# Where the last four queries are projected, in a kernel of two attentions and a feed-forward layer

## The chip, the core and the metric

The kernel runs on one core of a Trainium2 chip. Its time is the device time of one execution in microseconds (us). Smaller is better.

The core has a matrix engine (TensorE, PE in the rows, its weight loads PEld), VectorE (DVE), ScalarE (ACT), GpSimd (POOL) and SyncE (SP), which issues most transfers. Each runs its own list of instructions in order, and they meet by semaphores: an instruction waits until a counter has reached a number. TensorE writes its results to eight banks of a memory of their own (bank0 to bank7), from which VectorE and ScalarE fetch them.

## What is computed

There are 16 batches of 128 rows by 256 columns, all in float32. Cut to what matters here:

```python
# first attention (x): 16 heads of 16 columns, over the batch's 128 context rows
Q = layernorm(x) @ Wq
K, V = ctx @ Wk_b[bucket], ctx @ Wv_b[bucket]        # weights chosen row by row among 8
x = x + tanh(g_xattn) * (softmax(mask(Q K^T / 4)) V @ Wo + bo)
# second block (y) on y = layernorm(x)
# (rows chosen by a router's top 128, which here are all of the batch's rows, in the order of their scores)
h = rmsnorm(y, g1)
q, k, v = split(h @ W_qkv.T)
x_attn = softmax(causal(q k^T / 4)) v @ W_out.T
h2 = rmsnorm(y + x_attn, g2)
x_ff = silu(h2 @ W1.T) * (h2 @ W2.T) @ W3.T
x = x + tanh(g_ffn) * (y + x_attn + x_ff)
```

The change touches Q alone: for each batch b, the normalised rows are transposed and multiplied by Wq.

## The kernel before

**The stages.** First the context rows are sorted by bucket, and their keys and values are projected tile by tile; in between, the whole first attention of batch 0 is done. Then comes the **query phase**. For b = 1 to 15, `turn_xn(b)` transposes the normalised rows of batch b on TensorE into bank 6 or 7 in turn, `copy_xn(b)` on ScalarE fetches them to `xn_t`, `project_q(b)` multiplies them by Wq (8 matmul records of 128x128), and `copy_q(b)` on ScalarE puts the query into `q_all` (named `wkv_sb` in the rows, whose memory it uses). TensorE's order is: transposes of b + 1, projection of b. ScalarE's is: copy of the transposes b + 1, copy of the query b. The transposes of b wait until the copy of the transposes b - 2 is done, as both use one bank. After query 8, the keys of batch 1, which a transfer gathers, are transposed. Queries 14 and 15 are only transposed in this phase, not projected. At its end stand the masks (`shutx`, `closed_b`) and the first scores of batch 1.

**The steps.** `step(n)` does at the same time the first attention of batch n ("x" in the names), the second attention of batch n - 1 ("y") and the feed-forward layer of batch n - 2. Steps 1 and 2 are written out, steps 3 to 14 are a loop of pairs, and four more follow. The order of each engine's work within a step is the order in which the code is written. TensorE's order in step 1, where no feed-forward layer runs yet, is:

1. queries and keys of batch 0's second attention (`wqkv_sb`), into bank 4 (`sy[0]`);
2. the transposes of the maxima of batch 1's scores ("turned maxima", `turn_max`), which VectorE must first reduce and split into terms;
3. the transpose of the router's scores, batch 1's scores once more the other way round, and from these the maxima are subtracted; ScalarE's exponentials follow;
4. the masks and the scores of the second attention, then batch 1's values weighed, batch 0's values, batch 2's keys transposed;
5. **the projections of queries 14 and 15**, into `sx[1]` and `sx[2]`;
6. the output projection of batch 1, from which VectorE makes h, with GpSimd's power in between;
7. the turned maxima of the second attention, its second scores, and the subtraction;
8. the transposes of h, the values weighed, and the masks and first scores of batch 2 (`first_scores(1)`).

ScalarE's copies stand in the same way in a written order: in step 1, `copy_q(14)` and `copy_q(15)` follow the copy of batch 0's values.

**Counters that the change touches.** `qx_in_psum` counts projected queries, `qx_t_ready` those copied, `xn_t_ready` the copied transposes. SyncE waits for `qx_t_ready` before it moves a batch's query to its place of use. Since transposes and queries are copied in the order of the batches, a number of the counter stands for a batch.

The functions that the diff touches, and what calls them:

Of the kernel before, what the change touches and what calls it, by code (L numbers as in the profile page):

```python
# [20 lines left out]
ACT = mybir.ActivationFunctionType  # L21
# [36 lines left out]
QUERIES_FIRST = 8  # L58
QUERIES_LAST = range(B - 2, B)
BY_DVE = 4  # L60
# [36 lines left out]
def build(nc, x, ctx_in, ctx0_t, times, times_t, bucket, bucket_t, pad, pad_t, g_x, g_f, wq, wkv, wo, bo,  # L97
          w_router, wqkv_t, wout_t, g1, g2, w1t, w2t, w3t, out):
    stack = ExitStack()
    with stack:  # L100
# [173 lines left out]
        def up_bank(i, m):  # L274
            return sx[(TAIL_BANK if isinstance(m, int) and m >= B - 2 else UP_BANK)[i]]

        def home_q(b):
            if b in QUERIES_LAST:
                return sx[1 + QUERIES_LAST.index(b)]
            return sx[1] if b == 0 else sy[b % 2]  # L280
# [389 lines left out]
        def _(act):  # L670
# [23 lines left out]
            def copy_xn(b):  # L694
                act.wait_ge(xn_in_psum, b + 1)
                act.activation(xn_t[b % 2][:, :, :], three(banks[7 - b % 2]), ACT.Copy
                               ).then_inc(xn_t_ready, 1)

            def copy_q(b):
                act.wait_ge(qx_in_psum, b + 1)  # L700
                act.activation(qx_t[:, :, :] if b == 0 else q_all[:, b, :, :], three(home_q(b)), ACT.Copy
                               ).then_inc(qx_t_ready, 1)
# [58 lines left out]
            def step(n, p, full=False):  # L761
# [6 lines left out]
                if has.y:  # L768
                    act.wait_ge(qk_in_psum, n)
                    act.activation(qk_t[:, :, :], sy[0][:, :].rearrange("p (c m) -> p c m", c=C), ACT.Copy).then_inc(qk_t_ready, 1)  # L770
                if has.x:
                    act.wait_ge(maxx_in_psum, n + 1)
                    act.activation(maxx_t[:, :, :], turned_max(sy[3]), ACT.Copy).then_inc(maxx_t_ready, 1)
# [27 lines left out]
                if has.y:  # L801
                    act.wait_ge(reducedy, G * n - 1)
                    fill(sy[2], shuty_t[:, :], filledy2)
                    act.wait_ge(vy_in_psum, n)
                    act.activation(vy[:, :, 0:HD], sx[2][:, 0:D].rearrange("p (h d) -> p h d", h=H), ACT.Copy
                                   ).then_inc(vy_ready, 1)
                    if has.n == 1:
                        for b in QUERIES_LAST:
                            copy_q(b)
                    act.wait_ge(reducedy, G * n)  # L810
                    fill(sy[3], shuty_t[:, :], filledy2)
                    act.wait_ge(maxy_in_psum, n)
                    act.activation(maxy_t[:, :, :], turned_max(sx[2]), ACT.Copy).then_inc(maxy_t_ready, 1)
# [7 lines left out]
                if has.f and has.next:  # L821
                    act.wait_ge(hidden_ready, 3 * n - 4)
                    fill(sx[1], shut_now[p][:, 0, :], filledx1)
                    act.wait_ge(x1_ready, n + 1)
                    act.wait_ge(kx_t_ready, n + 2)
                    fill(sx[3], shut_now[p][:, 0, :], filledx1)
                    act.wait_ge(hidden_ready, 3 * n - 3)
                    fill(sx[2], shut_now[p][:, 0, :], filledx1)
                if has.x:
                    act.wait_ge(h_in_psum, n + 1)  # L830
                    act.activation(h_t[:, :, :], three(sy[3]), ACT.Copy).then_inc(h_t_ready, 1)
# [26 lines left out]
        def _(pe):  # L858
# [134 lines left out]
            def project_q(b):  # L993
                pe.wait_ge(xn_t_ready, b + 1)
                at_least(pe, qx_t_ready, b - 1)
                project(home_q(b), wq_sb, xn_t[b % 2]).then_inc(qx_in_psum, 1)

            def first_scores(n, filled):
# [7 lines left out]
                if filled:  # L1006
                    pe.wait_ge(filledx1, G * (n - 1))
                else:
                    at_least(pe, pvx_taken, n + 1)
                    for g in range(G):  # L1010
                        add_mask(sx[g], shutx_l[:, n + 1, :])
# [64 lines left out]
            def step(n, p, full=False):  # L1076
                has = Parts(n, full)
                if has.y:
# [3 lines left out]
                    at_least(pe, qx_t_ready, QUERIES_LAST[0] if has.n == 1 else 0)  # L1082
                    project(sy[0], wqkv_sb[:, :, 0:2 * D], h_t, clear=1).then_inc(qk_in_psum, 1)
                if has.x:
                    pe.wait_ge(maxx_ready, n + 1)
# [14 lines left out]
                if has.y:  # L1100
# [4 lines left out]
                    if has.f:  # L1105
                        pe.wait_ge(filledy1, 2 * n - 2)
                    else:
                        add_mask(sy[0], shuty_l[:, :])
                        add_mask(sy[2], shuty_l[:, :])
# [20 lines left out]
                if has.n == 1:  # L1130
                    project_q(QUERIES_LAST[0])
                    pe.wait_ge(vy_ready, 1)
                    project_q(QUERIES_LAST[1])
                if has.f:
# [6 lines left out]
                if has.y:  # L1141
                    pe.wait_ge(vy_ready, n)
                    pe.wait_ge(maxy_ready, n)
                    at_least(pe, qx_t_ready, B if has.n == 1 else 0)
                    turn_max(sx[2], maxy_terms).then_inc(maxy_in_psum, 1)
# [5 lines left out]
                if has.f:  # L1151
                    ff_up(2, n - 2)
                if has.x:
                    pe.wait_ge(h_ready, n + 1)
# [474 lines left out]
```

## Time and profile before

| | |
|---|---|
| three timed executions | 457.94, 459.45, 459.56 us (median 459.45) |
| the profiled execution, its own time | 458.69 us |
| its span in the trace | 456.9 us |
| TensorE busy | 430.0 us, 94% |
| VectorE busy | 334.9 us, 73% |
| ScalarE busy | 276.8 us, 61% |
| GpSimd busy | 184.7 us, 40% |
| the chain of waits that ended last | TensorE 80%, VectorE 6%, ScalarE 5%, issue 4%, DMA 3%, GpSimd 2% |

The span runs from the first recorded instruction to the last; the profiled execution takes 1.8 us more by its own time, and times are compared with times. "Busy" is a sum over instructions. Matmuls are pipelined and overlap at their ends, so the busy time of neighbouring records can be more than the time between their starts: a run of 8 records of a query's projection lasts 1.06 us in the timeline, but the next work starts 0.89 us after it did. The chain of waits goes back from the last instruction, at each step to what released it, or to the instruction ahead of it on its engine.

### The profile page before, as it was taken

Reading aid. Unit: us, or ns where it says so; the run is one execution under the profiler, and the core shown is the slowest. Engines: PE = TensorE matmul, PEld = TensorE weight load, DVE = VectorE, ACT = ScalarE, POOL = GpSimd, SP = SyncE. Lnnn points to the kernel's source line nnn. Section 1 sums busy time; section 2 is a strip of 40 time slices with the busy share of each in tenths; the row PEclk is TensorE's granted clock in tenths of the full one; section 3 lists DMA queues with packets and bytes.
Section 4 is the critical chain, followed back from the end, with each engine's and each line's share of the span. In section 5 each row is a group of like instructions: output and inputs, shape, how many; then the busy total and the mean of one; then the engine's idle time right before and its main releaser. Section 6 shows DMA issues by size and latency. Waiting matters only on the chain.

```text
span 456.9 us, 11780 instructions
## 1 busy us (share of the span) xinstructions
PE 430.0 (94%) x4153; PEld 324.9 (71%) x4153; DVE 334.9 (73%) x968; ACT 276.8 (61%) x587; POOL 184.7 (40%) x396
## 2 busy tenths in 40 slices
PE   2989999988899999999999999999999999999897
PEld 1445454975587878787878887878787787878576
DVE  6615578266787978787879787979797887878553
ACT  1033444556676777767677777676777677765231
POOL 6478607742533434243434343433343434320200
PEclk9999999999999999999999999999999999999999
DMA  6759973700001010101000000000010101000000
GB/s 199 252 162 361 255 240 117 241 24 13 24 13 48 3 48 1 46 9 37 23 23 23 23 23 23 23 23 26 20 34 11 34 11 46 0 14 1 12 1 24
DMA packets 18737, 28.73 MB, mean 63 GB/s; under 512 B 3310, under 2 KB 11032, under 8 KB 18712
## 3 DMA queue, kind: packets, MB, share of 16 engines
q1 hardware_dynamic: 15160, 21.18, 13.4%
q0 software_dynamic: 2256, 6.82, 5.7%
q10 hardware_dynamic: 1296, 0.41, 0.4%
q8 instruction: 15, 0.25, 0.2%
q14 instruction: 10, 0.08, 0.1%
HBM read 18.57 MB, written 7.86 MB: 58 GB/s over the span
## 4 chain that ended last, share of the span: by engine, by line
PE 80%; DVE 6%; ACT 5%; issue 4%; DMA 3%; POOL 2%; SPq 0%; POOLq 0%
PE bank L974 17%; PE bank L933 12%; PE bank L982 10%; PE bank L903 8%; PE bank L953 7%; PE bank L912 7%; PE bank L961 6%; PE bank L1125 3%; PE bank L869 3%; ACT bank L715 3%; PE bank L891 2%; DMA wkv_sb<-in_wkv 2%; PE bank L939 1%; DMA kv_raw<-kv_sorted,kv_index 1%; DVE shuty_t L1392 1%
## 5 line engine op out<-in xcount | busy, mean ns | idle before, releaser
L715 ACT ACTIVATE bank<-shut_now 128x512 f32<-128x512 bf16 x112 | 65.8, 600 | 56.2 <-DVE maxx_pad L1333 36.1
L974 PEld LDWEIGHTS bank<-tile_ctx,w_pad 128*128 128x128 f32 x704 | 82.2, 192 | 12.4 <-issue 7.2
L974 PE MATMUL bank<-tile_ctx,w_pad 128*128 128x128 f32 x704 | 89.5, 280 | 0.5 <-ACT tile_ctx L776 0.5
L1333 DVE TENSOR_REDUCE maxy_pad<-bank 128x4 f32<-128x512 f32 x64 | 39.8, 685 | 30.4 <-PE bank L933 30.4
L982 PE MATMUL bank<-w_pad,tile_ctx 128*128 128x256 f32 x192 | 51.3, 394 | 0.0
L1333 DVE TENSOR_REDUCE maxx_pad<-bank 128x4 f32<-128x512 f32 x64 | 41.0, 685 | 7.8 <-PE bank L933 6.9
L578 POOL TENSOR_TENSOR powy_out<-square,neg_half 128x2 f32<-128x2 f32 x16 | 11.5, 716 | 83.0 <-DVE square L1399 83.0
L903 PE MATMUL bank<-wkv_sb,tile_ctx_t 128*128 x88 | 41.7, 598 | 0.6 <-ACT tile_ctx_t L692 0.5
L982 PEld LDWEIGHTS bank<-w_pad,tile_ctx 128*128 128x128 f32 x192 | 34.2, 189 | 10.6 <-issue 7.1
L715 ACT ACTIVATE bank<-shuty_t 128x512 f32<-128x512 bf16 x64 | 38.0, 598 | 2.1 <-DVE maxy_pad L1333 1.7
L710 ACT ACTIVATE probsy<-bank 128x512 f32<-128x512 f32 x64 | 33.1, 602 | 6.7 <-PE bank L946 6.6
L568 POOL TENSOR_TENSOR split_held<-neg_half 1x1 f32<-1x1 f32 x64 | 14.9, 232 | 51.4 <-ACT kx_t L800 26.8
L710 ACT ACTIVATE probsx<-bank 128x512 f32<-128x512 f32 x64 | 32.8, 593 | 2.9 <-PE bank L946 2.9
L578 POOL TENSOR_TENSOR powh_out<-powh_in,neg_half 128x2 f32<-128x2 f32 x16 | 11.4, 710 | 50.8 <-DVE powh_in L1328 50.8
L912 PEld LDWEIGHTS bank<-h_t,wqkv_sb 128*128 128x128 f32 x256 | 31.0, 192 | 1.1 <-issue 0.3
L912 PE MATMUL bank<-h_t,wqkv_sb 128*128 128x128 f32 x256 | 31.3, 275 | 0.0
L1347 DVE STREAM_TRANSPOSE mixed_blocks<-bank 128x512 f32<-128x512 f32 x32 | 22.6, 705 | 8.8 <-PE bank L953 8.8
L1415 DVE SCALAR_TENSOR_TENSOR tile_ctx<-tile_ctx,bank 128x256 f32<-128x256 f32 x48 | 19.8, 413 | 8.4 <-ACT tile_ctx L723 8.4
L536 POOL DMA_INDIRECT tile_ctx<-in_ctx,tile_index x22 | 22.9, 1041 | 6.6 <-issue 6.0
L903 PEld LDWEIGHTS bank<-wkv_sb,tile_ctx_t 128*128 128x128 f32 x88 | 15.1, 190 | 12.4 <-issue 12.3
L560 POOL TENSOR_TENSOR kv_held<-neg_half 1x1 f32<-1x1 f32 x16 | 3.0, 185 | 49.6 <-issue 49.5
L933 PE MATMUL bank<-ky_split,qk_t 32*128 32x256 f32 x256 | 18.3, 400 | 4.5 <-ACT bank L715 3.5
(214 smaller groups left out, 913.9 us busy)
## 6 DMA issues: line engine op xcount, KB each, us to landing
wkv_sb<-in_wkv SPq DMA_DIRECT2D x8, 512.0 KB, 10.3
kv_sorted<-probsy SPq DMA_DIRECT2D x12, 256.0 KB, 6.4
kv_sorted<-w_pad SPq DMA_DIRECT2D x10, 256.0 KB, 3.4
out<-tile_ctx SPq DMA_DIRECT2D x16, 128.0 KB, 1.7
qx_t<-wkv_sb SPq DMA_DIRECT2D x15, 128.0 KB, 2.0
x_all<-in_x SPq DMA_DIRECT2D x3, 512.0 KB, 8.3
time_rows<-in_times SPq DMA_DIRECT2D x1, 960.0 KB, 5.5
wqkv_sb<-in_wqkv_t SPq DMA_DIRECT2D x1, 768.0 KB, 9.6
```

The lines of the kernel that those rows point to most:

```text
L536: pool.indirect_dma_start(out=tile_ctx[:, i, :], out_offset=None, in_=ctx_in, in_offset=bass.IndirectOffsetOnAxis(ap=tile_index[:, i:i + 1 ...
L578: pool.tensor_tensor(dst[:, :], src, neg_half[:, :], ALU.pow).then_inc(done, 1)
L710: act.activation(probs[:, g, :, :], side[g][:, :].rearrange("p (c m) -> p c m", c=C), ACT.Exp, scale=SCALE).then_inc(done, 1)
L715: act.activation(bk[:, :].rearrange("p (c m) -> p c m", c=C), mask.unsqueeze(1).to_broadcast([P, C, P]), ACT.Copy, scale=NEG).then_inc(don ...
L903: ins = pe.matmul(banks[6 - i % 2][:, :], tile_ctx_t[i % 2][:, k, :], wkv_sb[:, k, bass.ds(expert, 1), :].rearrange("p a n -> p (a n)"), s ...
L912: ins = pe.matmul(dst[:, m * P:(m + 1) * P], w[:, k, m * P:(m + 1) * P], act_t[:, k, :], start=(k == 0 and m < clear), stop=(k == KC - 1), ...
L933: ins = pe.matmul(side[g][:, k * 2 * P:(k + 1) * 2 * P].rearrange("p (e m) -> p e m", e=2), a[rows, k, :], b[rows, k, :, :], start=False, ...
L953: ins = pe.matmul(bk[SLOT * g:SLOT * g + SLOT, c * P:(c + 1) * P], v[:, (H // KC) * (c // 2) + 2 * g + c % 2, :], probs[:, g, c, :], start ...
L961: ins = pe.matmul(dst, attn_t[:, k, :], w[:, k, :], start=(clear and k == 0), stop=(k == KC - 1), skip_group_check=True)
L974: ins = pe.matmul(bk[:, j * P:(j + 1) * P], w[:, k, c * P:(c + 1) * P], h2_t[:, k, :], start=(j + k == 0), stop=(k == KC - 1), skip_group_ ...
L982: ins = pe.matmul(sy[1][:, 0:D], hidden[:, n * P:(n + 1) * P], w3_pad[:, n, :], start=(i + j == 0), stop=(i == 2 and j == 1), skip_group_c ...
L1333: ins = dve.tensor_reduce(pad[:, :, g, 0], side[g][:, :].rearrange("p (c m) -> p c m", c=C), AX.X, ALU.max)
```

## The change

`QUERIES_LAST` is now batches 12 to 15, not 14 and 15. All fifteen are transposed in the query phase as before, but only queries 1 to 11 are projected there. In step 1, query 12 is projected ahead of the turned maxima (item 2 above), queries 14 and 15 where they were, and query 13 after the subtraction of the second attention, ahead of the transposes of h (item 8). ScalarE's copies stand at the matching places: query 12 between the copy of the step's queries and keys and that of the maxima, query 13 between the exponentials of the second attention and the copy of h.

The transposes of batches 12 and 13 no longer go to `xn_t`, which only holds two, but to memory of `tile_ctx` (`late`). `turn_of` gives a batch's turn in the new order 12, 14, 15, 13, for the counters. There are two new places where TensorE waits for copied queries: ahead of step 1's own masks of the second attention (query 12's copy, as it shares `sy[2]`), and ahead of the masks of batch 2's scores (all sixteen).

```diff
-QUERIES_LAST = range(B - 2, B)
+QUERIES_LAST = range(B - 4, B)
+        def turn_of(b):
+            return QUERIES_LAST[(0, 3, 1, 2)[QUERIES_LAST.index(b)]] if b in QUERIES_LAST else b
+
+        def home_xn(b):
+            if b in QUERIES_LAST[0:2]:
+                return late[:, (b - QUERIES_LAST[0]) * D:(b - QUERIES_LAST[0] + 1) * D].rearrange("p (k m) -> p k m", k=KC)
+            return xn_t[b % 2][:, :, :]
+
         def home_q(b):
             if b in QUERIES_LAST:
-                return sx[1 + QUERIES_LAST.index(b)]
+                return (sy[2], sx[1], sx[1], sx[2])[QUERIES_LAST.index(b)]
...
                     act.activation(qk_t[:, :, :], sy[0][:, :].rearrange("p (c m) -> p c m", c=C), ACT.Copy).then_inc(qk_t_ready, 1)
+                if has.n == 1:
+                    copy_q(QUERIES_LAST[0])
                 if has.x:
                     act.wait_ge(maxx_in_psum, n + 1)
...
-                        for b in QUERIES_LAST:
+                        for b in QUERIES_LAST[2:4]:
                             copy_q(b)
...
+                if has.n == 1:
+                    copy_q(QUERIES_LAST[1])
                 if has.x:
                     act.wait_ge(h_in_psum, n + 1)
...
             def project_q(b):
-                pe.wait_ge(xn_t_ready, b + 1)
-                at_least(pe, qx_t_ready, b - 1)
-                project(home_q(b), wq_sb, xn_t[b % 2]).then_inc(qx_in_psum, 1)
+                pe.wait_ge(xn_t_ready, B if b in QUERIES_LAST else b + 1)
+                at_least(pe, qx_t_ready, turn_of(b) - 1)
+                project(home_q(b), wq_sb, home_xn(b)).then_inc(qx_in_psum, 1)
...
                     at_least(pe, pvx_taken, n + 1)
+                    at_least(pe, qx_t_ready, B if n == 1 else 0)
                     for g in range(G):
                         add_mask(sx[g], shutx_l[:, n + 1, :])
...
                     project(sy[0], wqkv_sb[:, :, 0:2 * D], h_t, clear=1).then_inc(qk_in_psum, 1)
+                if has.n == 1:
+                    project_q(QUERIES_LAST[0])
                 if has.x:
                     pe.wait_ge(maxx_ready, n + 1)
...
                     else:
+                        pe.wait_ge(qx_t_ready, QUERIES_LAST[0] + 1)
                         add_mask(sy[0], shuty_l[:, :])
...
                 if has.n == 1:
-                    project_q(QUERIES_LAST[0])
+                    pe.wait_ge(probsx_ready, G * n + G)
+                    project_q(QUERIES_LAST[2])
                     pe.wait_ge(vy_ready, 1)
-                    project_q(QUERIES_LAST[1])
+                    project_q(QUERIES_LAST[3])
...
-                    at_least(pe, qx_t_ready, B if has.n == 1 else 0)
+                    at_least(pe, qx_t_ready, B - 1 if has.n == 1 else 0)
...
                     ff_up(2, n - 2)
+                if has.n == 1:
+                    project_q(QUERIES_LAST[1])
                 if has.x:
                     pe.wait_ge(h_ready, n + 1)
```

How the instructions stand, first on TensorE at the end of the query phase and the start of step 1, before. `xn_all` is the transposes' input, `xn_t` with `wq_sb` a query's projection, `h_t` with `wqkv_sb` the queries and keys of the second attention, `maxx_pad` the turned maxima. The rows begin with the transposes of batch 13, then come query 12, the transposes of batch 14, query 13, the transposes of batch 15 and the masks. A float32 matmul is one row's unit here and two records in the trace.

```order
L891 MATMUL bank<-ident,xn_all 128x128 x2
L912 MATMUL bank<-xn_t,wq_sb 128x128 x4
L891 MATMUL bank<-ident,xn_all 128x128 x2
L912 MATMUL bank<-xn_t,wq_sb 128x128 x4
L891 MATMUL bank<-ident,xn_all 128x128 x2
L925 MATMUL bank<-shutx,closed_b 128x512 x4
L933 MATMUL bank<-kx_split,qx_t 128x256 x8
L912 MATMUL bank<-h_t,wqkv_sb 128x128 x8
L939 MATMUL bank<-ident_b,maxx_pad 128x128 x4
L1090 MATMUL bank<-ident,score 128x128
```

The same place now, from the projection of query 11 on (`tile_ctx` with `wq_sb` is the projection of query 12):

```order
L924 MATMUL bank<-xn_t,wq_sb 128x128 x4
L903 MATMUL bank<-ident,xn_all 128x128 x6
L937 MATMUL bank<-shutx,closed_b 128x512 x4
L945 MATMUL bank<-kx_split,qx_t 128x256 x8
L924 MATMUL bank<-h_t,wqkv_sb 128x128 x8
L924 MATMUL bank<-tile_ctx,wq_sb 128x128 x4
L951 MATMUL bank<-ident_b,maxx_pad 128x128 x4
L1105 MATMUL bank<-ident,score 128x128
```

Two projections are gone from between the transposes, so that the six matmuls of the last three transposed batches stand in a row, and one projection stands ahead of the turned maxima.

TensorE in the second half of step 1, before, from the output projection of batch 1 to the masks of batch 2:

```order
L961 MATMUL bank<-wo_sb,attnx_t 128x256 x2
L939 MATMUL bank<-ident_b,maxy_pad 128x128 x4
L933 MATMUL bank<-qy_split,qk_t 128x256 x8
L946 MATMUL bank<-maxy_t,minus_rows 128x512 x4
L891 MATMUL bank<-ident,h 128x128 x2
L953 MATMUL bank<-probsy,vy 32x128 x16
L925 MATMUL bank<-shutx,closed_b 128x512 x4
```

and now:

```order
L973 MATMUL bank<-wo_sb,attnx_t 128x256 x2
L951 MATMUL bank<-ident_b,maxy_pad 128x128 x4
L945 MATMUL bank<-qy_split,qk_t 128x256 x8
L958 MATMUL bank<-maxy_t,minus_rows 128x512 x4
L924 MATMUL bank<-tile_ctx,wq_sb 128x128 x4
L903 MATMUL bank<-ident,h 128x128 x2
L965 MATMUL bank<-probsy,vy 32x128 x16
L937 MATMUL bank<-shutx,closed_b 128x512 x4
```

The projection of query 13 stands between the subtraction of the second attention's maxima and the transposes of h.

## Rows read from the trace of the kernel before

**Rows 1.** The page: busy time and share of the span by engine.

```profile
PE 430.0 (94%) x4153; PEld 324.9 (71%) x4153; DVE 334.9 (73%) x968; ACT 276.8 (61%) x587; POOL 184.7 (40%) x396
```

**Rows 2.** Windows by stage: length, busy us and instructions by engine, granted clock, DMA.

```profile
89.60:95.80 6.20, 6.18 (x55) 6.14 (x56) 2.85 (x4) 3.60 (x12) 5.27 (x12) 1.00 0.18 59
188.20:210.00 21.80, 21.47 (x241) 17.32 (x238) 18.26 (x51) 15.94 (x33) 8.50 (x20) 1.00 0.08 24
```

**Rows 3.** Chain of waits, end of the query phase: start us, us, what.

```profile
94.72 0.89 PE bank L912 x8
95.61 0.22 PE bank L891 x2
95.83 0.86 PE bank L925 x4
```

**Rows 4.** Timeline of TensorE, start of step 1: start, us, instruction, [idle before <-releaser].

```profile
97.70 2.05 PE L912 MATMUL bank<-h_t,wqkv_sb 128*128 128x128 f32 x16
100.83 0.40 PE L939 MATMUL bank<-ident_b,maxx_pad 128*128 128x128 bf16 x4 [1.07 <-DVE maxx_pad L1339]
...
102.84 0.39 PE L946 MATMUL bank<-maxx_t,minus_rows 32*128 32x512 bf16 x4
```

**Rows 5.** Timeline of TensorE, end of step 1 and start of step 2.

```profile
112.92 0.39 PE L946 MATMUL bank<-maxy_t,minus_rows 32*128 32x512 bf16 x4
114.64 0.44 PE L891 MATMUL bank<-ident,h 128*128 128x128 f32 x2 [1.33 <-DVE h L1375]
...
116.48 1.04 PE L925 MATMUL bank<-shutx,closed_b 128*128 128x512 bf16 x4
...
119.52 1.95 PE L912 MATMUL bank<-h_t,wqkv_sb 128*128 128x128 f32 x16
```

**Rows 6.** Timeline of TensorE, query phase, from query 11's projection on.

```profile
92.33 1.06 PE L912 MATMUL bank<-xn_t,wq_sb 128*128 128x128 f32 x8
93.23 0.38 PE L891 MATMUL bank<-ident,xn_all 128*128 128x128 f32 x2
...
95.67 1.03 PE L925 MATMUL bank<-shutx,closed_b 128*128 128x512 bf16 x4
```

**Rows 7.** Timeline of ScalarE, query phase: transposes 12, query 11, transposes 13.

```profile
92.60 0.38 ACT L696 ACTIVATE xn_t<-bank 128x256 f32<-128x256 f32 x1
...
93.43 0.39 ACT L701 ACTIVATE wkv_sb<-bank 128x256 f32<-128x256 f32 x1 [0.45 <-PE bank L912]
93.71 0.38 ACT L696 ACTIVATE xn_t<-bank 128x256 f32<-128x256 f32 x1
```

**Rows 8.** Timeline of TensorE and ScalarE, middle of step 1.

```profile
107.88 0.38 PE L919 MATMUL bank<-ident,kv_raw 128*128 128x128 f32 x2
...
109.10 0.38 ACT L805 ACTIVATE vy<-bank 128x256 f32<-128x256 f32 x1
...
109.53 1.16 PE L912 MATMUL bank<-xn_t,wq_sb 128*128 128x128 f32 x8 [0.37 <-ACT vy L805]
```

**Rows 9.** Timeline of VectorE, last prepare and first reduction of step 1.

```profile
91.28 2.85 DVE L1507 TENSOR_SCALAR w_pad<-w_pad,g_col 128x768 f32<-128x768 f32 x4 [8.34 <-DMA w_pad<-in_w3t]
97.84 2.48 DVE L1333 TENSOR_REDUCE maxx_pad<-bank 128x4 f32<-128x512 f32 x4 [3.70 <-PE bank L933]
```

**Rows 10.** Timeline of GpSimd: the gather of batch 2's keys and values.

```profile
94.34 1.06 POOL L549 DMA_INDIRECT kv_raw<-kv_sorted,kv_index  x1 [0.15 <-issue]
```

**Rows 11.** Timeline of ScalarE, start of step 1.

```profile
100.89 0.58 ACT L770 ACTIVATE qk_t<-bank 128x512 f32<-128x512 f32 x1
101.37 0.59 ACT L773 ACTIVATE maxx_t<-bank 128x512 bf16<-128x512 bf16 x1
```

**Rows 12.** Timeline of ScalarE, end of step 1: the copy of h.

```profile
115.28 0.41 ACT L831 ACTIVATE h_t<-bank 128x256 f32<-128x256 f32 x1
```

More of the change, by code:

```diff
@@ L695, in copy_xn @@
                 act.wait_ge(xn_in_psum, b + 1)
-                act.activation(xn_t[b % 2][:, :, :], three(banks[7 - b % 2]), ACT.Copy
+                act.activation(home_xn(b), three(banks[7 - b % 2]), ACT.Copy
                                ).then_inc(xn_t_ready, 1)
             def copy_q(b):
-                act.wait_ge(qx_in_psum, b + 1)
+                act.wait_ge(qx_in_psum, turn_of(b) + 1)
                 act.activation(qx_t[:, :, :] if b == 0 else q_all[:, b, :, :], three(home_q(b)), ACT.Copy
```

## Prediction

> **What bounds the kernel now.** I read the busy shares first. TensorE is busy for 94% of the span and the next engine, VectorE, for 73% [rows 1]; both are averages over stages with different limits, so they say only where to look. The windows by stage say more [rows 2]: in 89.6 to 95.8, the second half of the preparation of the queries, TensorE is busy for 6.18 of 6.20 us; in 188.2 to 210, a step of the loop, for 21.47 of 21.80. The granted clock is 1.00 of the 2.4 GHz level in both. Then the chain of waits, around the place that changes [rows 3]: it runs through TensorE alone there, in a pattern that repeats for each query, 0.89 us of projection and 0.22 us of the next query's transposes, until the masks of batch 1's scores begin (95.83 in the chain, 95.67 in the timeline, whose starts I use from here on). So a projection taken out of that phase is time taken from the path, as far as no one else is late. Last I looked for TensorE's idle time in step 1, since that is where the change puts the work: 1.07 us ahead of the turned maxima, ended by VectorE [rows 4], and 1.33 us ahead of the transposes of h, ended by VectorE as well [rows 5].
>
> **What is removed from the query phase.** Before, 13 queries (1 to 13) are projected there; after, 11. The two removed cost 8 matmul records each, 0.89 us as the chain counts them, so 2 x 0.89 = 1.78 us leaves TensorE's queue. That is the upper end of what the phase can give. What is late next is ScalarE: all 15 transposes stay, their results go through two banks in turn, and the transposes of a query wait until the copy of the query two before is done. I follow it with the times of this execution, in which nothing changes up to query 11.
> - Query 11 is projected from 92.33, and the transposes of query 13 start at 93.23 [rows 6]. ScalarE copies the projection at 93.43 and the transposed query 13 at 93.71, for 0.38 us, to 94.09 [rows 7].
> - The transposes of query 14 can follow directly, at 93.45: they want the copy of query 12, done at 92.60 + 0.38 = 92.98 [rows 7].
> - The transposes of query 15 want the copy of query 13: done at 94.09. The nearest row of a TensorE instruction that waits for a ScalarE copy has that copy at 109.10 for 0.38 us and the matmul at 109.53, 0.05 us later [rows 8]. So they start at 94.14, not at 93.67 as they would without the wait.
> - They last 0.22 us, and the masks start at 94.36. Before, they started at 95.67 [rows 6]. The saving is 95.67 - 94.36 = 1.31 us; 0.47 of the 1.78 us turn into a new wait for ScalarE.
> A restart after idle time costs a little: transposes after a wait last 0.44 us in the record at 114.64, against 0.38 in the run without a break [rows 5, 6]. That may take 0.06 off, so 1.25 to 1.31; I take 1.3.
>
> At this place a page of the Trainium skill would have it a little worse. The rows show consecutive ScalarE copies starting 0.28 us apart (93.43 and 93.71) though each lasts 0.38: they overlap [rows 7]. Advanced Engine Details and Errata, section The Read-Write Bubble, says that on ScalarE and VectorE the memory latency shows as a bubble because instructions are not pipelined with each other. By that rule the copy of query 13 would start after the one before has ended, 0.10 us later, and the saving would be 1.21; by the rows it is 1.31. I go by the rows, which here disagree with the rule.
>
> **The start of step 1.** For the shift to survive, everything that the first scores and step 1 want must already be there 1.3 us earlier. The last prepare of VectorE in this stretch starts at 91.28 and takes 2.85, so VectorE is free at 94.13 and waits 3.70 us for the scores [rows 9]. The gather of batch 2's keys and values is issued by GpSimd at 94.34, after work that the change leaves alone, and TensorE wants it at 107.88, over 10 us later [rows 8, 10]. The copy of query 11, which step 1's first projection now waits for (before: that of query 13), is at 93.43 [rows 7], that projection at 97.70 [rows 4]. So from 95.67 on all engines move together by 1.3 us. In what follows I keep the old clock readings.
>
> **Query 12, ahead of the turned maxima.** Eight records, 0.89 us. The projection before it starts at 97.70 and has 16 records, 16/8 x 0.89 = 1.78, so it ends at 99.48; the turned maxima start at 100.83, when VectorE has split them [rows 4, 9]. The gap between is 1.35 us and query 12 ends at 100.37, 0.46 before. Cost on TensorE: nothing; without that cover, 0.89. Both ends of the gap come from VectorE's reductions of scores that TensorE itself produced, so the gap moves with the shift. The copy on ScalarE stands between the copy of the step's queries and keys (100.89) and that of the maxima (101.37) [rows 11]. It has its input at 100.37 + 0.2, before ScalarE comes to it, so it holds nothing up by waiting; it pushes the maxima's copy by 0.28, or 0.38 at the most. Behind the maxima's copy stand the exponentials, but they wait for TensorE's subtraction anyway, which starts at 102.84 [rows 4]. The maxima's copy ended at 101.37 + 0.59 = 101.96 and now ends at 102.24 to 102.34, still half a us early. Cost: nothing. GpSimd's splits of queries and keys hang on the copy at 100.89, which is ahead of the new one. The new wait ahead of the masks of the second attention asks for a copy that is then done for over 1 us.
>
> **Queries 14 and 15** take the places that 14 and 15 had: no difference beyond an already met wait.
>
> **Query 13, ahead of the transposes of h.** The last matmuls before it start at 112.92 and are over 0.39 later, at 113.31; the transposes of h start at 114.64 [rows 5]. That is 1.33 us; 0.89 fits and leaves 0.44. VectorE's path to h does not touch the query. Cost: nothing; uncovered, 0.89. On ScalarE the copy comes between the four exponentials and the copy of h at 115.28 [rows 12], which is pushed to 115.56 and ends by 116.0; its reader, the projection of step 2, starts at 119.52 [rows 5], so 3.5 us are spare. The new wait is the one ahead of batch 2's scores: TensorE holds the masks, the scores, the output projection and step 2 behind it. The query's copy runs from 115.28 to 115.66, and TensorE gets to the masks at 116.48 [rows 5], 0.8 us later. Cost: nothing. SyncE's transfer of batch 3's query now waits for all sixteen copies, but it also waits for the subtraction of step 2, which is later than 119.52.
>
> **Sum.** -1.78 (two projections) + 0.47 (new wait for ScalarE) + 0 + 0 = -1.31, rounded -1.3 us. The profiled execution took 458.69 us with a span of 456.9, so it would take 457.4. The median of the runs shown is 459.45, 0.76 more than the profiled one, as executions of one kernel differ by 1.6 us (457.94 to 459.56). Against the median I forecast 459.45 - 1.3 = 458.1 us, 0.3% less. Nothing multiplies it: step 1 is passed once, and the later steps, of 21.8 us [rows 2], keep their instructions and their order.
>
> **Rivals.**
> - More is saved: the copies don't hold the transposes, because the wait is shorter than I built it, and all of the 1.78 comes out: 457.7. For it speaks that the wait is only 0.47 us long and rests on overlaps of a few tenths; against it, that the copy of query 13 can't start before its transposes and the copy ahead are over.
> - Nothing is saved: something that doesn't depend on TensorE's query phase sets step 1, and the time freed becomes idle: 459.4. The candidates are VectorE's prepares and the gather; the rows give them 3.7 and over 10 us. The nearest thing to support is that TensorE is idle in step 1 at all, but each of its idle times there is ended by work that starts from its own results.
> - Slower: the cover is gone. Both inserted projections end on the path, since the idle times ahead of the maxima and of h are not free when the queue gets there (TensorE's records overlap at their ends, so that what the profile calls idle can be shorter for an instruction that is put there). The price is 2 x 0.89 = 1.78 against a gain of 1.31: +0.47, so 459.9. It decides once more than 1.31 of the 1.78 us is uncovered. Against it: the gaps are 1.35 (1.07 of it idle by the profile) and 1.33 us for 0.89 us of work each.
>
> **How the numbers follow.** Chances: my forecast 0.75, all of 1.78 saved 0.08, nothing saved 0.12, slower 0.05. About 0.5%, 2.3 us, is what a measurement of this kernel can tell from no change, and no case reaches it by itself; only the scatter of 1.6 us among executions on top of a case with a gain can. So same 0.86, faster 0.11, slower 0.03. The range goes from 456.6 (1.78 saved, and some 1.1 of the scatter) to 459.7 (nothing saved or the cover partly gone).
>
> **What would show it.** In the changed kernel the masks of batch 1's scores start 1.25 to 1.31 us earlier than 95.67 relative to the start of query 11's projection, with a wait of 0.4 to 0.5 us ahead of the last query's transposes that is ended by a copy of ScalarE. The idle time ahead of the turned maxima shrinks from 1.07 to about 0.2 to 0.5, that ahead of the transposes of h from 1.33 to about 0.4, and both are still ended by VectorE. Step 1 from its first scores to those of batch 2 lasts 116.48 - 95.67 = 20.81 us as before, and the loop's steps keep 21.8. I am wrong if batch 2's scores wait for a query's copy, if the maxima's subtraction waits for ScalarE, or if step 1 grows by what the query phase loses.

## The result: 0.3 to 0.4% less time

The changed kernel takes 458.15 us (median, 457.04 to 459.51), the kernel before 459.76 (457.94 to 461.80). The ratio is 0.9958 with a 95% interval of 0.9944 to 0.9972. Two later sets of runs of the same changed kernel gave 0.9968 (0.9949 to 0.9986) and 0.9972 (0.9954 to 0.9990). The three average 0.9966, 1.6 us less. The forecast was 458.1 us, 1.3 us less than the median it started from. That 458.15 came so close is in part luck: the forecast started from the median of three executions, 459.45, and the 20 of this set have 459.76; the profiled stretches below show a gain of 1.19 us. Two executions of the kernel before, 626.87 and 2421.63 us long in the set of e7 and e8, were slow ones and are left out of that set's ratios. The profiled execution took 457.04 us with a span of 455.3, 1.6 us shorter than the one shown of before.

The page after. The busy times answer to [rows 1]; the work is the same, and so is the number of matmul records. (A projection's float32 matmul is two records, as said above; a transpose is one, x2 for the two of a batch.)

```profile
span 455.3 us, 11781 instructions
PE 429.8 (94%) x4153; PEld 324.8 (71%) x4153; DVE 335.0 (74%) x968; ACT 276.7 (61%) x587; POOL 184.3 (40%) x396
PEclk9999999999999999999999999999999999999999
```

Since each execution starts its query phase at another moment (more on that below), I cut both traces at three marks: the start of the transposes of batch 1's keys, after query 8; the first masks of batch 1, where the query phase ends; the first masks of batch 2, where step 1 ends. The windows of the changed kernel, with the columns of [rows 2]:

```profile
89.24:94.10 4.86, 4.46 (x39) 4.22 (x39) 2.88 (x4) 2.91 (x9) 4.20 (x11) 1.00 0.17 56
94.10:114.91 20.81, 18.61 (x216) 13.48 (x214) 13.53 (x35) 12.74 (x27) 7.57 (x20) 1.00 0.07 20
```

and the same two stretches of the kernel before:

```profile
89.62:95.67 6.05, 6.05 (x55) 6.04 (x55) 2.85 (x4) 3.45 (x12) 5.25 (x12) 1.00 0.18 59
95.67:116.48 20.81, 16.62 (x199) 11.62 (x197) 13.55 (x35) 12.45 (x26) 6.68 (x19) 1.00 0.07 20
```

That is nearly the whole story. The end of the query phase went from 6.05 to 4.86 us, 1.19 less. Step 1 lasts 20.81 us in both, with TensorE busy for 18.61 us of it and not 16.62: the two projections went into time that was idle. After the third mark, before needs 456.9 - 116.48 = 340.42 us, the changed kernel 455.3 - 114.91 = 340.39. The remaining 0.4 us by which the spans differ lies ahead of the first mark (89.62 and 89.24), where both kernels do the same work and where executions of one program differ by more than that (see e2).

TensorE at the end of the query phase, answering to [rows 6]:

```profile
91.95 1.06 PE L924 MATMUL bank<-xn_t,wq_sb 128*128 128x128 f32 x8
92.85 0.60 PE L903 MATMUL bank<-ident,xn_all 128*128 128x128 f32 x4
93.85 0.41 PE L903 MATMUL bank<-ident,xn_all 128*128 128x128 f32 x2 [0.40 <-ACT tile_ctx L704]
94.10 1.03 PE L937 MATMUL bank<-shutx,closed_b 128*128 128x512 bf16 x4
```

The first row is query 11's projection, the second the transposes of batches 13 and 14 in one run. Then TensorE waits 0.40 us for ScalarE's copy of the transposed batch 13 (now in `tile_ctx`), before it may use that bank again for batch 15. The chain of waits, which ran through TensorE alone here [rows 3], now makes a detour over ScalarE:

```profile
93.02 0.02 issue
93.05 0.38 ACT wkv_sb L709
93.43 0.28 ACT tile_ctx L704
93.71 0.14 issue
93.85 0.41 PE bank L903 x2
94.26 0.86 PE bank L937 x4
```

In step 1 the two inserted projections stand where they were meant to, with what is left of the idle time behind them [rows 4, 5]:

```profile
98.02 1.06 PE L924 MATMUL bank<-tile_ctx,wq_sb 128*128 128x128 f32 x8
99.26 0.40 PE L951 MATMUL bank<-ident_b,maxx_pad 128*128 128x128 bf16 x4 [0.18 <-DVE maxx_pad L1358]
...
111.66 1.16 PE L924 MATMUL bank<-tile_ctx,wq_sb 128*128 128x128 f32 x8
113.06 0.44 PE L903 MATMUL bank<-ident,h 128*128 128x128 f32 x2 [0.24 <-DVE h L1394]
```

The idle time ahead of the turned maxima sank from 1.07 to 0.18 us, that ahead of the transposes of h from 1.33 to 0.24, and VectorE still ends both.

### The profile page after: what moved, and what is told of

Same layout as the page of the kernel before. It is cut to its first block, busy times and chain, and to the rows that moved or that the text cites. A ratio compares the mean times of both kernels' runs of the same rounds, so it can differ in the third digit from the quotient of the medians.

```text
span 455.3 us, 11781 instructions
## 1 busy us (share of the span) xinstructions
PE 429.8 (94%) x4153; PEld 324.8 (71%) x4153; DVE 335.0 (74%) x968; ACT 276.7 (61%) x587; POOL 184.3 (40%) x396
## 4 chain that ended last, share of the span: by engine, by line
PE 80%; DVE 6%; ACT 5%; issue 4%; DMA 3%; POOL 2%; SPq 0%; POOLq 0%
PE bank L986 18%; PE bank L945 12%; PE bank L994 10%; PE bank L915 8%; PE bank L965 7%; PE bank L924 6%; PE bank L973 6%; PE bank L1141 3%; PE bank L881 3%; ACT bank L723 3%; PE bank L903 2%; DMA wkv_sb<-in_wkv 2%; PE bank L951 1%; DMA kv_raw<-kv_sorted,kv_index 1%; DVE shuty_t L1411 1%
```

## The experiments

They came in four sets, each timed beside executions of the kernel before on the same chip (e1 to e4; e5 and e6; e7 and e8; e9 and e10). For each, the table has the three stretches of its one profiled execution in us. Where a program was profiled again they repeat to a few hundredths of a us, the last one to 0.1, while timed runs of one program spread over up to 6 us (458.36 to 464.52 for the kernel before in the last set).

| kernel | keys' transposes to masks | step 1 | masks of batch 2 to the end | timed ratio to before (95%) |
|---|---|---|---|---|
| before | 6.05 | 20.81 | 340.42 | |
| e1, before again | 6.06 | 20.80 | 340.33 | 1.0002 (0.9981 to 1.0022) |
| changed | 4.86 | 20.81 | 340.39 | 0.9958 (0.9944 to 0.9972) |
| e2, changed again | 4.86 | 20.81 | 340.42 | 0.9968 (0.9949 to 0.9986) |
| e9, changed once more | 4.86 | 20.81 | 340.40 | 0.9972 (0.9954 to 0.9990) |
| e3, one query moved | 5.10 | 20.81 | 340.39 | 0.9992 (0.9971 to 1.0014) |
| e4, changed with a third bank | 4.26 | 20.80 | 340.34 | 0.9954 (0.9937 to 0.9971) |
| e5, both new projections twice | 5.00 | 20.81 | 340.41 | 0.9969 (0.9948 to 0.9991) |
| e6, e4 and query 11 to step 2 | 3.41 | 20.81 | 340.43 | 0.9935 (0.9912 to 0.9958) |
| e7, e6 and query 10 to step 1 | 2.64 | 20.80 | 340.35 | 0.9913 (0.9880 to 0.9947) |
| e10, e7 again | 2.64 | 20.82 | 340.45 | 0.9925 (0.9902 to 0.9948) |
| e8, e7 and query 9 to step 1 | 2.18 | 20.87 | 340.40 | 0.9910 (0.9875 to 0.9945) |

### Does it gain more than the trace shows? (e1, e2, e9)

The timed gain, 1.9 us by the ratio, was more than the 1.19 us of the marks, which would be a ratio of 0.9974.

> The kernel before once more under another name, to see how far two medians of the same program stand apart. Every theory: ratio 1.000, with an interval of about 0.002 to each side. If the ratio leaves 0.998 to 1.002, the difference between the 1.2 us that the two traces show and the 1.9 us of the timed runs is scatter.

> The changed kernel once more. Theory T (the gain is only what the query phase gives up, 1.19 us as the trace shows): ratio 0.9974, and from the first masks of batch 1 to those of batch 2 again 20.81 us. Rival R (something beyond the query phase gains another 0.7 us in most executions, which the profiled one does not show): ratio 0.996 or less again.

> The changed kernel a third time. The two timed ratios so far are 0.9958 and 0.9968, and 1.19 us of the trace would be 0.9974. If only the query phase gains, this one lies around 0.9974 with the scatter of 0.002; a third one at 0.9965 or below would mean that something beyond it gains in most executions.

The kernel before against itself gave 1.0002, so the comparison isn't tilted. The changed kernel gave 0.9968, close to the rival's bound, and 0.9972, close to the trace's 0.9974. Only the first of its three intervals leaves 0.9974 out, by 0.0002, and the average of 0.9966, with about 0.001 to each side, holds it. The traces of all three profiled executions have the same stretches. So no trace shows a gain beyond the query phase.

The timed runs do show one difference that the profiles don't have. In the set of e2, 12 of the 35 executions of the kernel before ran at a mean granted clock of 0.996, with a median of 461.56 us; the other 23, at 0.999 or 1.000 (1.000 is the 2.4 GHz level throughout), have 459.31. Over all the compared executions of the kernel before that have a clock on record, 29 of 83 lie at 0.993 to 0.996. So do 2 of the 12 of e1 and 7 of the 12 of e3, which moves one query. None does of the 95 executions of the kernels that move two or more, the 44 of the changed kernel among them. Without these executions the medians of before and changed differ by 0.65 us in the set of e2 and by 0.48 in that of e9, less than the marks' 1.19, so in these sets all that the timing had beyond it comes with them. No profile caught one (every kernel's profiled execution has 0.999 or 1.000), so in which stretch the clock is lower, and why two moved projections go with its absence, stays open.

Another part of the scatter is seen when the traces are compared at their start. The first projections of the context wait for the weights. First the changed kernel's profiled execution of 457.04 us, then that of e2, 459.63 us:

```profile
9.21 10.24 PE L881 MATMUL bank<-wkv_sb,tile_ctx 128*128 128x512 f32 x20 [4.85 <-DMA wkv_sb<-in_wkv]
```

```profile
9.30 11.63 PE L881 MATMUL bank<-wkv_sb,tile_ctx 128*128 128x512 f32 x20 [4.87 <-DMA wkv_sb<-in_wkv]
```

The same 20 records take 1.4 us longer, at a granted clock of 1.00 in both. In e2 the masks of batch 1 start at 96.67 and not at 94.10; the rest of these 2.6 us is spread over the preparation behind. A comparison by span of two single profiles would have found the change slower.

### One query instead of two (e3)

The edit, cut to two of its places; the remark is not in the code:

```diff
-QUERIES_LAST = range(B - 4, B)
+QUERIES_LAST = range(B - 3, B)
...
-                if has.n == 1:
-                    project_q(QUERIES_LAST[1])       # ahead of the transposes of h
```

> One part of the change alone: only query 13 leaves the query phase, for the place ahead of the turned maxima. Theory T (the copies of ScalarE hold the last transposes once two projections are gone): with one projection gone nothing waits, so the query phase is shorter by the full 0.89 us and the second removal is worth only 0.30; from the start of query 11's projection to the masks of batch 1 it takes 2.45 us (before 3.34, changed kernel 2.15). Rival (each removal is worth half of 1.19, as the wait is spread over both): 2.75 us. Time: 0.9 us under before by T, 0.6 by the rival; the trace tells them apart, not the timing.

From the start of query 11's projection to the masks it takes 95.20 - 92.76 = 2.44 us. The whole 0.89 us of the one removed projection came out, with no wait:

```profile
92.76 1.06 PE L922 MATMUL bank<-xn_t,wq_sb 128*128 128x128 f32 x8
93.65 0.38 PE L901 MATMUL bank<-ident,xn_all 128*128 128x128 f32 x2
93.87 1.06 PE L922 MATMUL bank<-xn_t,wq_sb 128*128 128x128 f32 x8
94.77 0.60 PE L901 MATMUL bank<-ident,xn_all 128*128 128x128 f32 x4
95.20 1.03 PE L935 MATMUL bank<-shutx,closed_b 128*128 128x512 bf16 x4
```

The second removal is then worth 2.44 - 2.15 = 0.29 us. The wait for ScalarE belongs to it alone. (The table has 0.95 for the first. The stretch begins with the keys' transposes, and the next work starts 0.22 us after them where they follow without idle time, as here and in e6, but 0.27 where they waited, as in before and the changed kernel.) The timed ratio, 0.9992, can't tell 0.9 us from nothing.

### A third bank for the last transposes (e4)

```diff
+        def home_turn(b):
+            return banks[4] if b == B - 1 else banks[7 - b % 2]
...
-                at_least(pe, xn_t_ready, b - 1)
+                if b == B - 1:
+                    pe.wait_ge(qx_t_ready, QUERIES_LAST[0] - 1)
+                else:
+                    at_least(pe, xn_t_ready, b - 1)
...
                     at_least(pe, qx_t_ready, QUERIES_LAST[0] if has.n == 1 else 0)
+                    at_least(pe, xn_t_ready, B if has.n == 1 else 0)
```

> The changed kernel with the transposes of the last query in a third bank (bank4, which query 10 has left), so that they wait for no copy of transposes. Theory T: the wait of 0.40 us ahead of them goes, and the masks start 1.56 us after the start of query 11's projection (1.78 less than before: 0.89 for the projection and 3 x 0.22 for transposes make 1.55), 0.59 us earlier than in the changed kernel; step 1 stays at 20.81 us; 1.8 us under before. Rival (the wait only moves: the copies of ScalarE that still follow, or GpSimd's gather, which starts at 93.95, or the last prepare of VectorE, which ends at 93.75, hold step 1): the masks start earlier but step 1 grows by as much, and the time is that of the changed kernel.

The wait is gone, the six matmuls run without a break, and the masks start 1.55 us after query 11's projection:

```profile
93.31 1.06 PE L927 MATMUL bank<-xn_t,wq_sb 128*128 128x128 f32 x8
94.20 0.82 PE L906 MATMUL bank<-ident,xn_all 128*128 128x128 f32 x6
94.86 1.03 PE L940 MATMUL bank<-shutx,closed_b 128*128 128x512 bf16 x4
```

Step 1 keeps its 20.80 us. So the wait was for the bank, it cost 0.60 us (4.86 to 4.26), and nothing behind it holds step 1 when it goes. (The profile counts 0.40 us of idle time from the end of the record ahead. By starts the wait was 93.85 - 92.85 - 0.44 = 0.56, and the masks followed 0.25 and not 0.22 later.)

### How much do the idle times cover? (e5)

```diff
             def project_q(b):
...
+                if b in QUERIES_LAST[0:2]:
+                    project(home_q(b), wq_sb, home_xn(b))
                 project(home_q(b), wq_sb, home_xn(b)).then_inc(qx_in_psum, 1)
```

> The changed kernel with the projections of query 12 and of query 13 each done twice at their places in step 1 (the second pass writes the same values into the same bank), which measures how much cover is left there. Theory T (each projection is hidden by a wait for VectorE with little to spare): after query 12 there are 99.26 - (98.02 + 0.89) = 0.35 us left, after query 13 113.06 - (111.66 + 0.89) = 0.51; so the second passes cost 0.54 and 0.38 us, step 1 lasts 21.73 us against 20.81, and the gain over before sinks from 1.2 to 0.3 us. Rival A (the waits are much longer in truth, since VectorE follows TensorE): step 1 stays at 20.8. Rival B (nothing is hidden even now, the price is paid elsewhere): 22.6.

My theory fell here, rival A came out: step 1 stays at 20.81 us with two more projections in it. The timeline of TensorE shows where they went:

```profile
98.40 1.95 PE L924 MATMUL bank<-tile_ctx,wq_sb 128*128 128x128 f32 x16
100.18 0.39 PE L951 MATMUL bank<-ident_b,maxx_pad 128*128 128x128 bf16 x4
100.43 0.32 PE L1107 MATMUL bank<-ident,score 128*128 128x128 f32 x1
...
112.04 2.05 PE L924 MATMUL bank<-tile_ctx,wq_sb 128*128 128x128 f32 x16
113.93 0.38 PE L903 MATMUL bank<-ident,h 128*128 128x128 f32 x2
114.27 1.08 PE L965 MATMUL bank<-probsy,vy 128*32 128x128 f32 x32
```

The turned maxima did start late, 5.70 us after the masks (100.18 - 94.48), where the changed kernel has 5.16 (99.26 - 94.10), by the 0.54 I had worked out. But the next instruction on TensorE, the transpose of the router's scores, waits for VectorE anyway. In the changed kernel it stood like this, with an idle time of its own:

```profile
100.05 0.32 PE L1105 MATMUL bank<-ident,score 128*128 128x128 f32 x1 [0.39 <-DVE score L1400]
...
113.89 1.08 PE L965 MATMUL bank<-probsy,vy 128*32 128x128 f32 x32 [0.39 <-ACT probsy L718]
```

It starts 5.95 us after the masks in both kernels (100.05 - 94.10 and 100.43 - 94.48). The copy of the turned maxima is needed only by the subtraction, later still. In the same way the transposes of h are 0.49 late, and the matmul behind them, which waits for ScalarE's exponentials, starts 19.79 us after the masks in both. The cover of an inserted instruction is thus all idle time up to the first instruction whose own wait sets what follows, and not the first gap alone. Counted by starts in the changed kernel, the place ahead of the maxima has 0.35 us left in the first gap (99.26 - 98.02 - 0.89) and, as the four small matmuls take 0.25, 100.05 - 99.26 - 0.25 = 0.54 in the second: 0.89 together, and a second projection is 0.89 long. The kernel did lose 0.14 us in the query phase of its one profile (5.00 and not 4.86), in the masks' start after the last transposes, 0.39 instead of 0.25 us. The profile gives no releaser for it ("issue" ahead of the weight load), and I don't know its cause.

### Further on the same way (e6, e7, e10, e8)

The edits, cut to where the work is placed; the remarks are not in the code:

```diff
# e6, on e4: query 11 in step 2, the last two transposes in the banks of queries 9 and 10
-            return banks[4] if b == B - 1 else banks[7 - b % 2]
+            return banks[4] if b == B - 1 else banks[5] if b == B - 2 else banks[7 - b % 2]
...
                     project(sy[0], wqkv_sb[:, :, 0:2 * D], h_t, clear=1).then_inc(qk_in_psum, 1)
                 if has.n == 1:
                     project_q(QUERIES_LAST[1])
+                if has.n == 2:
+                    project_q(QUERIES_LAST[0])       # into sy[3]; copied behind the maxima
# e7, on e6: ahead of step 1's turned maxima
                     project_q(12)
+                    project_q(10)                    # into sy[3]; copied behind the maxima
# e8, on e7: ahead of the transposes of h
                     project_q(13)
+                    project_q(9)                     # into sx[2]
```

> A further step on e4: query 11 leaves the query phase too, for step 2, between that step's queries and keys and its turned maxima; the transposes of batches 14 and 15 use the banks that queries 9 and 10 have left. Theory T: from the start of query 10's projection to the masks of batch 1 it takes 0.89 + 4 x 0.22 = 1.77 us (before 4.45), so 2.67 less; step 1 stays at 20.81. In step 2 the gap before the turned maxima is from 117.94 + 1.78 = 119.72 to 120.62, 0.90 us for a projection of 0.89: from the first masks of batch 2 to the turned maxima of step 2 5.72 to 5.80 us (changed kernel 5.71). Sum -2.6 us against before, ratio 0.9943. Rival (a gap that is only just long enough is not free, or the copy of the query holds the masks behind it): that stretch grows to over 6.2 us and the time is that of e4. Rival 2 (the scores of batch 1 come too early for VectorE's last prepare, which ended at 93.75 in the changed kernel): VectorE reduces them late and step 1 grows.

From query 10's projection to the masks it takes 93.36 - 91.50 = 1.86 us (1.77 expected; eight transposes in a row take 0.24 each and not 0.22). Step 2's turned maxima start 119.89 - 114.17 = 5.72 us after the masks of batch 2, without idle time ahead of them: a gap of 0.90 took a projection of 0.89.

```profile
118.99 1.05 PE L929 MATMUL bank<-tile_ctx,wq_sb 128*128 128x128 f32 x8
119.89 0.40 PE L956 MATMUL bank<-ident_b,maxx_pad 128*128 128x128 bf16 x4
```

Neither rival came out: VectorE still waits 1.08 us for the first scores.

> e6 and one more: query 10 also leaves the query phase, for the place ahead of step 1's turned maxima, behind query 12 (two projections there, as in the doubled kernel, where the second cost nothing). Its copy stands behind that of the maxima. Theory T2 (what the cover ahead of the turned maxima can take is not the first idle time but what is left until the scores' transpose, so a second projection is free): from the start of query 9's projection to the masks of batch 1 0.9 + 5 x 0.24 = 2.1 us, step 1 stays at 20.81, ratio 0.992, some 3.4 us under before, 0.8 under e6. VectorE, which waited 1.08 us for the first scores in e6, still waits some 0.2. Rival (the doubled kernel's free second pass was free only since it produced nothing new: here the copy of query 10 or the wait for it ahead of the masks of the second attention costs): step 1 grows by 0.3 to 0.9.

> e7 once more beside the changed kernel. From the trace of e7, 3.5 us under before after the query phase's start: ratio 0.9924, and 2.3 us under the changed kernel. From the transposes of batch 1's keys to the masks 2.6 us, step 1 20.8.

The sixth moved query is also free. Query phase 2.64 us, step 1 20.80; from the keys' transposes on, e7 is 6.05 - 2.64 = 3.4 us shorter than before, and the timed ratio of e10 is 0.9925, where 0.9924 was expected. (That of e7, 0.9913, stands against nine executions of the kernel before, six of them at a granted clock of 0.996.) VectorE's first reduction shows how little is left of its wait, from 3.70 us before [rows 9] to 0.30:

```profile
92.21 2.91 DVE L1542 TENSOR_SCALAR w_pad<-w_pad,g_col 128x768 f32<-128x768 f32 x4 [8.57 <-DMA w_pad<-in_w3t]
95.42 2.48 DVE L1368 TENSOR_REDUCE maxx_pad<-bank 128x4 f32<-128x512 f32 x4 [0.30 <-PE bank L952]
```

> e7 and one more: query 9 also leaves the query phase, for the place ahead of the transposes of h, behind query 13. Theory T3 (the gain ends where VectorE's last prepare, which waits for the feed-forward weights and ends at 94.46 in e6, is later than the first scores of batch 1): the query phase is another 0.7 to 0.9 us shorter, but VectorE no longer waits for the scores, they wait for it for about 0.7; step 1 grows by that, so the time is that of e7 within 0.3 us. Rival (VectorE's prepare is not a bound, the weights land earlier when the phase is shorter): step 1 stays at 20.81 and the time is 0.8 us under e7.

The timed medians came out as expected, 456.37 against 456.43 us, but not by the mechanism of T3. The query phase gave only 0.46 us, since TensorE waits for ScalarE's copies again:

```profile
91.42 0.60 PE L911 MATMUL bank<-ident,xn_all 128*128 128x128 f32 x4
92.43 1.06 PE L911 MATMUL bank<-ident,xn_all 128*128 128x128 f32 x8 [0.40 <-ACT tile_ctx L707]
93.33 1.03 PE L945 MATMUL bank<-shutx,closed_b 128*128 128x512 bf16 x4
```

VectorE did reach its bound, its reduction follows its prepares with no wait:

```profile
95.58 2.47 DVE L1370 TENSOR_REDUCE maxx_pad<-bank 128x4 f32<-128x512 f32 x4
```

But that cost step 1 0.07 us (20.87 and not 20.80), not 0.7. So e8 is 0.4 us under e7 by the marks, which the timing (0.9910 and 0.9913) doesn't resolve. In all, moving six queries beats both kernels: e7 and e10 stand at 0.9913 and 0.9925, with medians of 456.43 and 456.35 us; the changed kernel had 458.86 in the same set as e10, 2.5 us more, and 2.2 more by the marks.

## The prediction, point by point

**What bounds.** Right. The path ran through TensorE's query phase, and what came off it there came off the end: the stretches after it kept their length in all twelve profiles, step 1 to 0.07 us and the rest to 0.12.

**The two removed projections, and the wait that replaces a part.** The mechanism was right: 1.78 us off TensorE's queue, and the transposes of batch 15 held by the copy of batch 13. The size was a little off: 1.31 was worked out and rounded to 1.3, 1.19 measured. The transposes of batch 15 start 93.85 - 91.95 = 1.90 us after query 11's projection and not 1.81, as the step from the end of the copy to the matmul is 0.14 us and not the 0.05 of [rows 8]; and the masks follow 0.25 and not 0.22 later. The difference shows in the terms too: 1.78 less 0.59, where the prediction had 0.47. The allowance of 0.06 for the restart went in this direction but was too small. e3 and e4 confirm both parts: one removal alone gives all of its 0.89, and another bank gives the rest back.

**The overlapping copies on ScalarE.** The Trainium skill (Advanced Engine Details and Errata, The Read-Write Bubble) states that on ScalarE the memory bus is not pipelined between instructions. From this the prediction concluded that the records of two copies can't overlap. That does not follow from the sentence, and the rows of the changed kernel show the copies 0.28 us apart at 0.38 each (93.05 and 93.33 in the timeline of ScalarE), as before; so these rows speak against the prediction's reading, not against the page. The saving of 1.21 by that reading was nearer to the measured 1.19 than my 1.31, but by luck: what I had missed lay between ScalarE's end and TensorE's start.

```profile
93.05 0.38 ACT L709 ACTIVATE wkv_sb<-bank 128x256 f32<-128x256 f32 x1 [0.45 <-PE bank L924]
93.33 0.38 ACT L704 ACTIVATE tile_ctx<-bank 128x256 f32<-128x256 f32 x1
93.59 0.39 ACT L704 ACTIVATE xn_t<-bank 128x256 f32<-128x256 f32 x1
```

**Query 12.** Right: it costs nothing. The maxima's copy starts at 100.07, 5.97 us after the masks, where before it started 101.37 - 95.67 = 5.70 after [rows 11]; 0.27 later, as forecast, and the subtraction still doesn't wait for it (7.17 us after the masks in both). What the prediction had wrong is the size of the cover. It gave 0.46 us as what remains; e5 and e7 put in another 0.89 for nothing. I looked at the first gap and not at the second one behind it. It changed nothing in the sum.

```profile
99.81 0.37 ACT L709 ACTIVATE wkv_sb<-bank 128x256 f32<-128x256 f32 x1
100.07 0.60 ACT L783 ACTIVATE maxx_t<-bank 128x512 bf16<-128x512 bf16 x1
```

**Query 13, and the wait of batch 2's scores.** Right: the copy starts at 113.70 and ends at 114.12, TensorE reaches the masks at 114.91, 0.8 us later:

```profile
113.70 0.42 ACT L709 ACTIVATE wkv_sb<-bank 128x256 f32<-128x256 f32 x1
```

The rest of the idle time, forecast as 0.44, is 0.24 by the profile, which counts it from the end of the projection's record, 1.16 us after its start; the next work could start after 0.89.

**The start of step 1.** Right: VectorE waited 2.52 us for the first scores where it had waited 3.70, a difference of 1.18:

```profile
96.27 2.49 DVE L1352 TENSOR_REDUCE maxx_pad<-bank 128x4 f32<-128x512 f32 x4 [2.52 <-PE bank L945]
```

**The rivals.** "More is saved" needed the copies not to hold the transposes; they did, for 0.40 us. "Nothing is saved" fell with the unchanged 20.81 us of step 1. "The cover is gone" fell with it, and e5 found room for twice the work. The prediction held 0.5% for the least that timing can tell from no change; with 20 executions of each the interval was 0.14% to each side, and 0.42% was told. Open is why the timed gain is 1.6 us on average over three sets, against 1.19 in the traces: in the two sets where the clock of the kernel before is on record, it goes with the executions at a lower granted clock, which the prediction did not reckon with.

## What to carry to other kernels

When work is taken out of a dense phase, what stays there sees a faster neighbour: each removed piece may be worth its full price until a buffer with two places becomes the bound (here the first removal gave 0.89 us, the second 0.29), and a third place gives that back. When work is put into an idle time, its cover is all idle time up to the next instruction whose own wait sets what follows; a doubled insertion shows whether there is room for that much more. Where executions differ by more than the change, cut the traces at marks on either side of it: the two stretches around the change repeat to 0.02 us here in programs whose times spread over 2 us and more. Look at the granted clock of every timed run as well: here two kernels differed in how many of their executions had the lower one, which moved the medians, and no profile showed it.

## What the runs showed of the hardware

The step from the end of a ScalarE copy to a TensorE instruction that waits for it was 0.05 us in one place (109.48 to 109.53, [rows 8]) and 0.14 us in another (93.71 to 93.85 in the changed kernel, 0.15 in its repeats e2 and e9). A run of ten transposes without other matmuls between them had a window (92.00 to 93.25 of e7) at a granted clock of 1.00, the 2.4 GHz level, at 0.25 us for each pair. The row of the window, then the timeline:

```profile
92.00:93.25 1.25, 1.25 (x12) 1.02 (x11) 1.04 (x2) 1.05 (x4) 1.25 (x4) 1.00 0.00 0
92.00 1.42 PE L910 MATMUL bank<-ident,xn_all 128*128 128x128 f32 x10
93.25 1.03 PE L944 MATMUL bank<-shutx,closed_b 128*128 128x512 bf16 x4
```
